# Attention scores by source chunk for both halves of a lane, and new instruction orders

## The edit

In stage S, unit u now takes one source chunk (of its stage's two) and makes its scores against all 512 target nodes of the lane: three matmuls of 512 columns where there were six of 256. Queries are kept per lane. The sums of a unit go to the banks of both halves, so the division of a half waits for both units. The e_buf tiles have the same size as before; the first no longer has the name `gates`. `play` and `graph` are dropped: the orders are now a plain sort by the numbers in `PLAN` and `SHARED_PLAN`, all of which are new.

```diff
-    ("S scores", "pe", 2 * W, "bank0", "q_hi q_lo t_hi@{p} t_lo@{p} masked xv_copied"),
+    ("S scores", "pe", 3 * WIDE, "bank0", "q_hi@b q_lo@b t_hi@{p} t_lo@{p} masked xv_copied"),
...
-    "VT": [("O recip", "dve", 100, "recip", "bank1"),
+    "VT": [("O recip", "dve", 100, "recip", "bank1@b"),
...
 def timetable():
-    nodes, start = graph()
-    begun = play(nodes, planned(nodes), start)
-    order = {e: [] for e in ("pe", "act", "dve", "pool")}
-    for key in sorted(begun, key=lambda key: (begun[key], str(key))):
-        engine = nodes[key][0]
+    order = {"pe": [], "act": [], "dve": [], "pool": []}
+    entries = [(PLAN[op[0]][j][u], op[1], (op[0], i, u)) for i, (op, j) in enumerate(LIST) for u in range(UNITS)]
+    entries += [(SHARED_PLAN[what][c], SHARED[what, c][0], (what, c)) for what, c in SHARED]
+    for _, engine, entry in sorted(entries, key=lambda e: (e[0], str(e[2]))):
         if engine != "dma":
-            order[engine].append(key if isinstance(key[0], str) else (LIST[key[1]][0][0], key[1], key[0]))
+            order[engine].append(entry)
...
-        q_hi, q_lo = per_unit("q_hi", [P, HN], F32R), per_unit("q_lo", [P, HN], F32R)
-        gates = per_unit("gates", [P, HC, HN])
+        q_hi, q_lo = per_lane("q_hi", [P, N], F32R), per_lane("q_lo", [P, N], F32R)
-        e_buf = [gates, per_unit("e_buf", [P, HC, HN])]
+        e_buf = [per_unit(f"e_buf{b}_", [P, N]) for b in range(HALVES)]
...
                 if op == "S scores":
-                    wait("q_hi")
-                    wait("q_lo")
+                    for unit in (k * HALVES, k * HALVES + 1):
+                        wait("q_hi", unit)
+                        wait("q_lo", unit)
...
-                    for c in range(HC):
-                        s = slice((layer * HC + c) * P, (layer * HC + c + 1) * P)
-                        scores = bank0[u][:, c * HN:(c + 1) * HN]
-                        pe.matmul(scores, t_hi[k][:, s], q_hi[u][:], start=True, stop=False)
-                        pe.matmul(scores, t_lo[k][:, s], q_hi[u][:], start=False, stop=False)
-                        mm = pe.matmul(scores, t_hi[k][:, s], q_lo[u][:], start=False, stop=True)
-                    mm.then_inc(sig["bank0"][u], 1)
+                    source = layer * HC + h_of(u)
+                    s = slice(source * P, (source + 1) * P)
+                    pe.matmul(bank0[u][:], t_hi[k][:, s], q_hi[k][:], start=True, stop=False)
+                    pe.matmul(bank0[u][:], t_lo[k][:, s], q_hi[k][:], start=False, stop=False)
+                    pe.matmul(bank0[u][:], t_hi[k][:, s], q_lo[k][:], start=False, stop=True)\
+                        .then_inc(sig["bank0"][u], 1)
                 if op == "S sum":
...
-                    for c in range(HC):
-                        for n in range(HC):
-                            first = layer == 0 and c == 0 and n == 0
-                            mm = pe.matmul(bank1[u][:, n * COLS:(n + 1) * COLS], e_buf[layer][u][:, c, n * P:(n + 1) * P],
-                                           xv[source][:, c, :], start=first, stop=layer == 1 and c == HC - 1,
-                                           skip_group_check=True)
+                    for n in range(C):
+                        begins = layer == 0 and h_of(u) == 0 and n % HC == 0
+                        mm = pe.matmul(bank1[k * HALVES + n // HC][:, n % HC * COLS:(n % HC + 1) * COLS],
+                                       e_buf[layer][u][:, n * P:(n + 1) * P], xv[k * HALVES + layer][:, h_of(u), :],
+                                       start=begins, stop=layer == 1, skip_group_check=True)
                     mm.then_inc(sig["bank1"][u], 1)
...
                 if op == "S masked":
                     wait("s_exp")
-                    dve.tensor_tensor(e_buf[layer][u][:], pair,
-                                      At_f[:, layer * HC:(layer + 1) * HC, own], ALU.mult)\
+                    dve.tensor_tensor(e_buf[layer][u][:], bank0[u][:], At_f[:, layer * HC + h_of(u), :], ALU.mult)\
                         .then_inc(sig["masked"][u], 1)
                 if op == "O recip":
-                    wait("bank1")
+                    for unit in (k * HALVES, k * HALVES + 1):
+                        dve.wait_ge(sig["bank1"][unit], at.now("bank1"))
```

More of the change, by code:

```diff
@@ L40 @@
 W = 3 * PASS
+WIDE = 228
 FULL = 224
@@ L202 @@
 SHARED_FOR["Y", FIRST_XA[1] + 1] = [("weights b", 0)]
[L205 to L218, removed]
@@ L219 @@
-DVE_FREES, POOL_FREES = 50, 90
-PLAN = {
[82 rows of a table removed]
-    23: (80373, 81669, 89385, 90681), 31: (116891, 117291, 125573, 126869), }, "norm moments": {
-    20: (71789, 75378, 81824, 81674), 24: (90708, 87990, 96522, 99113), 28: (107169, 108806, 113649, 118428),
-    32: (129625, 126281, 132942, 132083), }, "norm n_hi": { 20: (74160, 77553, 84936, 84089),
-    28: (109648, 111613, 116035, 120300), }, "norm n_lo": { 20: (74637, 78030, 85458, 84758),
-    28: (110363, 112090, 116512, 120777), }, "norm normed": { 20: (73349, 76818, 84296, 83449),
-    24: (91940, 89222, 97754, 100631), 28: (108956, 110973, 115280, 119660), 32: (130857, 127817, 134507, 133315), },
-    "norm rstd": { 20: (72499, 76088, 82869, 82199), 24: (91210, 88492, 97024, 99901),
-    28: (108184, 109693, 114151, 118930), 32: (130127, 126783, 133777, 132585), }, "norm stats": {
-    20: (71277, 74866, 81289, 80904), 24: (90196, 87478, 96010, 98601), 28: (106657, 108086, 113137, 117916),
-    32: (129113, 125769, 132430, 131571), }, "norm summed": { 20: (70815, 74196, 80569, 80164),
-    24: (89734, 87016, 95548, 97313), 28: (105417, 107319, 112370, 117149), }, "norm var_eps": {
-    20: (72274, 75863, 82101, 81974), 24: (90985, 88267, 96799, 99676), 28: (107959, 109468, 113926, 118705),
-    32: (129902, 126558, 133219, 132360), },
@@ new lines @@
+PLAN = {
[71 rows of a table added]
+    "norm moments": {20: (72202, 74788, 81285, 81947), 24: (89282, 89629, 96215, 97155), 28: (110646, 110993,
+    117788, 117441), 32: (127908, 125812, 133268, 132409),}, "norm n_hi": {20: (74196, 76943, 84212, 84724), 28:
+    (112518, 114260, 120539, 119968),}, "norm n_lo": {20: (74673, 77420, 84689, 85389), 28: (113010, 114737, 121145,
+    120445),}, "norm normed": {20: (73556, 76303, 83572, 84084), 24: (90514, 92196, 97710, 98902), 28: (111878,
+    113620, 119840, 119328), 32: (131071, 129604, 134833, 133641),}, "norm rstd": {20: (72704, 75573, 82322, 82992),
+    24: (89784, 90976, 96975, 98172), 28: (111148, 112340, 118748, 117943), 32: (130341, 126572, 134103, 132911),},
+    "norm stats": {20: (71482, 74068, 80351, 81435), 24: (88770, 87923, 95495, 96365), 28: (109876, 110261, 115777,
+    116929), 32: (125962, 125300, 132756, 131897),}, "norm summed": {20: (70812, 72886, 79889, 80950), 24: (88308,
+    87461, 95033, 95880), 28: (108596, 109236, 115010, 116162),}, "norm var_eps": {20: (72479, 75348, 82097, 82224),
+    24: (89559, 90364, 96750, 97640), 28: (110923, 111743, 118523, 117718), 32: (130116, 126347, 133545, 132686),},
@@ L318 @@
 }
 SHARED_PLAN = {
-    "adj hi": (22031, 22815, 23642, 24426,), "adj lo": (24900, 27680, 29800, 31880,),
-    "adjT hi": (5442, 6900, 7700, 8900,), "adjT lo": (6114, 7572, 8372, 9572,), "biases": (13385,),
-    "degree": (28275, 31940, 34215, 35380,), "diagonal": (27020, 31220, 33300, 34660,), "dinv": (40072,),
-    "dinv row": (40172,), "keep warm": (4630, 7204,), "lap diagonal": (51782, 54672, 57562, 61082,),
-    "lap hi": (54408, 56995, 60656, 63601,), "lap lo": (59752, 61722, 64452, 65842,),
@@ L325 @@
-    "lap rows": (50172, 52422, 55312, 58202,), "lap scaled": (53440, 56121, 59475, 62727,), "negative": (42083,),
[3 rows of a table removed]
+    "adj hi": (22511, 26799, 28095, 29559), "adj lo": (25231, 27489, 28969, 32469), "adjT hi": (5442, 6900, 7700,
+    8900), "adjT lo": (6114, 7572, 8372, 9572), "biases": (14688,), "degree": (30117, 32184, 35272, 37192),
+    "diagonal": (26711, 31089, 31809, 33949), "dinv": (45058,), "dinv row": (45158,), "keep warm": (4630, 8290),
+    "lap diagonal": (58958, 63358, 79730, 91646), "lap hi": (72986, 79989, 86719, 94051), "lap lo": (80370, 92658,
@@ L329 @@
+    94048, 95438), "lap rows": (55158, 57408, 78120, 86089), "lap scaled": (60206, 70995, 85389, 92416), "negative":
[3 rows of a table added]
 }
@@ L341 @@
         GIVEN[-1][op[3]] = GIVEN[-1].get(op[3], 0) + 1
-def name_of(key):
-    return LIST[key[1]][0][0] if isinstance(key[0], int) else key[0]
-def play(nodes, urgency, start):
-    after = {key: [] for key in nodes}
-    waits, at, begun = {}, {}, {}
-    free = dict.fromkeys(ENGINES, 0)
-    port = {"dve": 0, "pool": 0}
-    ready = {e: set() for e in ENGINES}
-    shares = {key for key, (e, _, _) in nodes.items() if e == "pool" or e == "dve" and name_of(key) in SHARES_PORT}
-    for key, (e, _, before) in nodes.items():
-        for b in before:
-            after[b].append(key)
-        waits[key], at[key] = len(before), start.get(key, 0)
-        if not before:
```

(119 more changed lines are left out.)

## The computation

```python
x = _layernorm(x + _L0_gnn_ref(x, adj, adj, ..., 5), axis=-1)   # 5 gated recurrent steps
x = _layernorm(x + _L1_gnn_ref(x, adj, adj, ...), axis=-1)      # Chebyshev hops, relu
x = _layernorm(x + _L2_gnn_ref(x, adj, q, k, v), axis=-1)       # attention, below
x = _layernorm(x + _L3_gnn_ref(x, adj, Ws, bias), axis=-1)      # scaled Laplacian, 3 orders

def _L2_gnn_ref(x, A_shape, q, k, v):
    Q = x @ q
    K = x @ k
    A = jnp.einsum('bnd,bmd->bnm', Q, K) / jnp.sqrt(128)
    A = jnp.tanh(A / 8.0) * 8.0
    A = jnp.exp(A) * A_shape
    A = A / jnp.sum(A, axis=-1, keepdims=True)
    return A @ x @ v
```

## Baseline

| what | value |
| --- | --- |
| timed runs, slowest core | 141.31, 141.58, 140.96 us |
| span of the profiled execution | 140.0 us (cores 138.9 to 140.0) |
| TensorE (PE) busy | 133.0 us, 95%, 1072 matmuls |
| weight loads (PEld) busy | 129.8 us, 93% |
| VectorE (DVE) busy | 102.6 us, 73% |
| ScalarE (ACT) busy | 90.7 us, 65% |
| GpSimd (POOL) busy | 53.6 us, 38% |
| share of TensorE in the chain that ended last | 81% |
| mean granted clock of TensorE, core 3 | 0.997 |

### One profiled run, no edit

How to read it: one execution, slowest core, us unless ns; L and a number is a source line. 1 busy time by engine, 2 the same in 40 slices (tenths; PEclk the granted TensorE clock), 3 DMA queues, 4 the chain that set the end, 5 groups by cost and what they waited for, 6 DMA issues and landing times.

```text
span 140.0 us, 3020 instructions; the slowest of 8 cores (138.9 to 140.0 us)
## 1 busy us (share of the span) xinstructions
PE 133.0 (95%) x1072; PEld 129.8 (93%) x1072; DVE 102.6 (73%) x332; ACT 90.7 (65%) x235; POOL 53.6 (38%) x73
## 2 busy tenths in 40 slices
PE   6979999999999999999999999999999999999960
PEld 6859999999999999999999899999999999999940
DVE  0458889599997878596999997374986986622673
ACT  3757699987687679999957833524698475324230
POOL 1000008969642269999423406230110261420131
PEclk9999999999999999999999999999999999999998
DMA  3899800000000420000000000000000000000112
GB/s 129 132 297 248 295 10 5 0 5 0 0 0 5 38 37 0 7 0 0 2 0 5 2 0 0 0 5 0 0 7 0 0 0 5 0 0 0 42 38 75
DMA packets 3135, 4.86 MB, mean 35 GB/s; under 512 B 560, under 2 KB 1456, under 8 KB 3120
## 3 DMA queue, kind: packets, MB, share of 16 engines
q1 hardware_dynamic: 2976, 4.59, 13.2%
q10 hardware_dynamic: 144, 0.07, 0.2%
HBM read 4.13 MB, written 0.53 MB: 33 GB/s over the span
## 4 chain that ended last, share of the span: by engine, by line
PE 81%; DVE 7%; DMA 5%; ACT 2%; issue 1%; SPq 1%; POOLq 1%; POOL 0%; DVEq 0%
PE bank L672 10%; PE bank L679 10%; PE bank L673 10%; PE bank L656 6%; PE bank L651 6%; PE bank L652 6%; PE bank L646 6%; PE bank L826 5%; DMA At_f<-adjT 5%; PE bank L733 4%; PE bank L768 3%; PE bank L767 3%; PE bank L773 2%; PE bank L814 1%; PE bank L816 1%; PE bank L815 1%
## 5 line engine op out<-in xcount | busy, mean ns | idle before, releaser
L1214 POOL TENSOR_TENSOR rstd<-rstd,neg_half 128x2 f32<-128x2 f32 x16 | 11.1, 698 | 40.1 <-DVE rstd L1117 40.1
L1210 POOL TENSOR_TENSOR t_lo<-hT,t_hi 128x256 fp32r<-128x256 f32 x16 | 11.8, 743 | 31.9 <-ACT t_hi L876 31.9
L672 PE MATMUL bank<-adjT_hi,n_hi 128*128 128x256 f32 x64 | 16.7, 286 | 0.0
L673 PE MATMUL bank<-adjT_lo,n_hi 128*128 128x256 f32 x64 | 16.4, 282 | 0.0
L876 ACT ACTIVATE n_hi<-bank 128x256 fp32r<-128x256 f32 x24 | 9.3, 389 | 8.7 <-PE bank L768 7.8
L679 PE MATMUL bank<-adjT_hi,n_lo 128*128 128x256 f32 x64 | 12.3, 287 | 0.0
L1041 DVE TENSOR_TENSOR n_lo<-bank,n_hi 128x256 fp32r<-128x256 f32 x24 | 10.1, 421 | 2.9 <-ACT n_hi L876 2.5
L672 PEld LDWEIGHTS bank<-adjT_hi,n_hi 128*128 128x128 f32 x64 | 12.1, 189 | 0.1
L673 PEld LDWEIGHTS bank<-adjT_lo,n_hi 128*128 128x128 f32 x64 | 12.2, 190 | 0.0
L651 PE MATMUL bank<-m_hi,w_hi 128*128 128x256 f32 x40 | 11.6, 293 | 0.0
L1041 DVE TENSOR_TENSOR q_lo<-bank,q_hi 128x256 fp32r<-128x256 f32 x24 | 10.1, 420 | 1.9 <-ACT q_hi L876 1.3
(11 more groups left out here) (161 smaller groups left out, 481.8 us busy)
## 6 DMA issues: line engine op xcount, KB each, us to landing
At_f<-adjT SPq DMA_DIRECT2D x4, 256.0 KB, 6.6
A_f<-adj SPq DMA_DIRECT2D x1, 1024.0 KB, 9.8
late_raw<-late_w SPq DMA_DIRECT2D x1, 576.0 KB, 10.6
x_in<-x SPq DMA_DIRECT2D x2, 256.0 KB, 5.3
w_raw<-w_w SPq DMA_DIRECT2D x1, 384.0 KB, 8.3
out<-x_nat SPq DMA_DIRECT2D x3, 128.0 KB, 1.9
dinv_row<-dinv_scratch SPq DMA_DIRECT2D x1, 256.0 KB, 4.9
u_raw<-u_w SPq DMA_DIRECT2D x1, 128.0 KB, 6.9
```

What stands on the lines that cost most here:

```text
L672: pe.matmul(b1, n_hi[k][:, c, :], mat_hi[:, c, own], start=start and c == 0, stop=False)
L673: pe.matmul(b1, n_hi[k][:, c, :], mat_lo[:, c, own], start=False, stop=False)
L1210: pool.tensor_tensor(t_lo[k][:, own], hT[u][:], t_hi[k][:, own].bitcast(F32), ALU.subtract)\
L1214: pool.tensor_tensor(rstd[u][:, 1, :], rstd[u][:, 0, :], neg_half[:, 0:HC], ALU.pow)\
```

## On the chip

Slower: a run takes 1.6% more time than it did.

The changed kernel takes 143.74 us (median of 4 runs, 143.37 to 144.37) against 141.42 us: a ratio of 1.0157, 95% interval 1.0126 to 1.0188. It is slower by 1.6%, outside the predicted range. The kernel before's time stands 1.68 to 1.84 us above the span of its slowest core in every execution that has both figures, not about 1 us. Ratios leave out one execution, at 157.33 us, in which the cores of one die showed a lower granted clock.

What follows compares the result with a forecast made beforehand. The prediction took TensorE to set the time. From 141.3 us it took off 0.3 for fewer score matmuls and added 0.1 for the coupling of the halves: 141.1 us, range 140.2 to 142.3.

Steps and rivals of the forecast that it cites:

- TensorE bounds the kernel and has no idle time that an order could fill: TensorE, where the change acts: busy for all of 100 to 110 us at full granted clock, next to no idle time.
- the coupling of the halves: Attention layer: first scores need both halves' queries, outputs both units' sums; mostly covered by overlapping lanes, at some 0.1 us.
- 512 columns take 0.226 us: Score matmuls on TensorE: half of 48 go, each with some 0.013 us fixed cost; 24 x 0.013 = 0.3 us saved.
- Changes of the kind of matmul: TensorE under the new orders: 0.08 us per switch between kinds; ten more or fewer are 0.8 us, either way.
- The strongest way to slower: TensorE without work once during tanh, exp and mask; two thirds of 1.2 us bare, plus kind changes: end at 142.4 us.
- the term for the new orders: Whole program reordered: only switches between matmul kinds were weighed, 0.8 us either way, with no amount in the sum.

## Looking back

### Why the prediction was wrong

Forecast were 141.1 us and most likely no measurable change; measured were 143.7 us against 141.4, slower by 1.6%.

**The main cause is a collision between VectorE and GpSimd that the new orders set up ahead of the attention layer.** They put two of GpSimd's passes for the fourth layer's matrix (the low part of the Laplacian, 1.28 us each) behind GpSimd's `rstd` (one over the standard deviation), so that they run beside VectorE's normalizing of the first lane in layer 2. That step of two instructions took 2.60 us in place of 0.60, and TensorE stood 1.0 us for it. With the old scores and the new orders the kernel took 143.13 us, a ratio of 1.0128 to the kernel before; with those two passes ahead of the norm's `rstd` and all else the same, 141.66 us and 1.0020 (0.9998 to 1.0041), which can't be told from the kernel before. The same two passes put behind `rstd` in the kernel before made it 1.2 us slower.

In the changed kernel itself the same move took 1.6 us off the middle cores' span (the median of the eight cores' spans), but only 0.9 us off the time, to 142.86 us. What was left there is 0.5 us of span, and 0.8 to 1.1 us of time outside the slowest core's span, which came only with score matmuls of 512 columns (and 24 matmuls less) and whose cause stays open.

Point by point:

- *TensorE bounds the kernel and has no idle time that an order could fill.* Right, and it should have been turned around: where an engine is full, a new order of the whole program can hardly win and can easily lose. The prediction noted the first half. For the second its sum had nothing, as its 0.1 us was for the coupling of the halves.
- *512 columns take 0.226 us, 0.3 us saved in all.* The pace was right: starts 0.23 us apart. With the two passes moved, the middle cores' span was 139.55 us with 512 columns and 139.75 with the same scores in halves, so 0.2 us. But the time did not fall: it was 142.86 us with 512 columns (ratio 1.0064 to 1.0164) and 142.10 in halves (1.0036 to 1.0089). The measured time stood 1.68 to 1.84 us above the slowest core's span for every kernel with 256-column scores, and up to 2.85 above it with 512. The sum took it for granted that time follows span.
- *Changes of the kind of matmul cost 0.08 us each and may add up to 0.8 us either way.* One such change costs 0.09 us in the trace after (0.32 us to the next start in place of 0.23). Their number was not counted, but it can't have been the main thing: with the two passes moved and the old scores, the new orders' span is within 0.5 us of the old one's (139.5 against 139.0 us for the middle cores).
- *The coupling of the halves costs 0.1 us, as lanes overlap.* Probably too small. In the new orders, with the passes moved, the coupled scores in matmuls of 256 columns were at a ratio of 1.0063 (1.0036 to 1.0089) to the kernel before and the uncoupled ones at 1.0020 (0.9998 to 1.0041). That is some 0.6 us, with intervals that just overlap, and 0.2 us in the middle cores' span. Played with the old priorities, which were made without it, the wide kernel took 148.0 us: TensorE stood idle for 2.9 us until the last queries were there, and its clock was at 1.2 GHz for some 6 us.
- *The strongest way to slower: TensorE without work while scores pass through tanh, exp and mask, 142.4 us.* The direction came true, by another way, and even this case lay 0.1 us above the range's end. TensorE's wait for masked scores was 0.3 us; 0.7 us more went to the copy of xv ahead of the first scores. Both stand, at 0.3 and 0.6 us, also in the kernel with new orders, old scores and the two passes moved, which is as fast as the one before.

The failed step is the term for the new orders, which stood at nothing in the sum, with only changes of the kind of matmul weighed, at up to 0.8 us either way. It looked only at TensorE's own sequence and at the attention layer; the runs showed some 1.5 us for the place of two GpSimd passes ahead of that layer (143.13 against 141.66 us). The two kernels' plans have it: the four `lap lo` numbers lay between 59,752 and 65,842 and now lie between 80,370 and 95,438, beside the first lane's `norm normed` in layer 2 at 90,514 and 92,196. The code of the kernel before even has the rule: its `play`, which works out the order, reckons GpSimd's operations and those VectorE operations that a set `SHARES_PORT` lists as taking turns, and `norm normed` is in that set. The change dropped both with `play`, and its plain sort has nothing in their place.

The trace of before also shows a small price of such a neighbour. In an earlier norm VectorE's pair took 1.17 us, not 0.60, beside one GpSimd pass of 0.74 us:

```profile
85.93 1.17 DVE L1122 TENSOR_SCALAR x_nat<-x_nat,moments,rstd 128x128 f32<-128x128 f32 x2
86.02 0.74 POOL L1218 TENSOR_TENSOR n_lo<-x_nat,n_hi 128x256 fp32r<-128x256 f32 x1 [0.49 <-ACT n_hi L876]
```

The Trainium skill, on the page "SBUF — State Buffer", section "SBUF: two separate sides", says that the port pair shared by VectorE and GpSimd is "an **exclusive lock**, not a bandwidth split": of a GpSimd instruction and a VectorE one in a two-port mode or with two inputs in SBUF, the one that starts first keeps the pair to its end. The traces agree on the blocking: 2.60 us of VectorE beside 2.52 us of GpSimd, and 0.60 us without. Which mode the normalizing runs in no trace shows.

What the wide form costs beside this, 0.6 us with the passes where they were (143.74 against 143.13), lies within the error of the two ratios. Its part outside the span is clear only with the passes moved, where the time stood 2.46 to 2.85 us above the slowest span with 512 columns and 1.69 to 1.77 with 256.

### What to carry to other kernels

When a change comes with a new order for every engine, read the order of the side work first. A pass on GpSimd that nobody waits for can hold up a VectorE instruction on the path; look for VectorE rows of one shape with two very different durations (0.60 and 2.60 us here), and for GpSimd rows that begin just before the long one. When a change drops the code that made an order, see what that code knew of operations that must take turns. To judge an order and an edit that came together, run the old code in the new order: here that one kernel held some 1.7 of the 2.3 us (143.13 and 143.74 against 141.42 us). And a coupling between independent streams is paid in the order, too: check whether the last input of the joined step is queued behind another stream's long chain.

### What was not expected of the hardware

- VectorE's two instructions were held through both of GpSimd's passes, though one pass ended in between: 2.60 us, the longest single instruction 1.37 us against 0.34 normally.
- Other VectorE work beside the same two passes was not held. With the passes moved to 88.7 us, the batch-norm statistics of x_nat took 0.49 us a pair, and an addition that reads a PSUM bank 0.41 us, as without a pass beside them.
- The time above the slowest core's span was 1.68 to 1.84 us in all runs of kernels with 256-column scores. With 512-column scores and 24 matmuls less it was 1.71 to 2.07, 1.90 to 2.55 and 2.46 to 2.85 us in three kernels. The cause stays open.
- With the wide scores in the old priorities, TensorE was idle for 2.9 us in the attention layer. Its granted clock was at the lower level before it began again and stayed there for some 6 us, at 0.43 us for a matmul of 512 columns in place of 0.23. The idle stretches of 1.0 us and 0.7 us in the changed kernel left the granted clock of their windows at 1.00.
